# Ternary weights turned by transposing transfers instead of by TensorE, x rows normalised on ScalarE, the weight scale found in one trip, and new orders of work on every engine

## The edit

- The 132 blocks of w1, w3 and w2 are no longer turned by TensorE and copied by VectorE. SyncE issues 26 transposing transfers from SBUF to SBUF: 11 of 128x512 float16 for w1, 11 for w3, and 4 of 128x1408 for w2 (whose rounding and sign now go in 4 pieces of 1365 columns in place of 11). The first exponential waits for the transfers of w1, `yt:0,0` and the first `down` for those of w2.
- The rows of x are normalised by ScalarE (`Identity` with scale and bias) and not by VectorE; GpSimd makes the bias with one more small instruction for each tile.
- The largest magnitude: VectorE puts the row maxima on a diagonal, and one product with ones gives all of them to each partition, where there were a turn and a spreading product.
- The sets of ones for k_stack are steps of their own, the float16 identity goes.
- All five lists are laid anew. (`ADDING` is 0, so the new branch in `sums` isn't taken.)

```diff
 "sp":
-        q:0 x_load:1 k:0 stack:0 k:1 q:1 weight_load:w3,0 q:2 weight_load:w3,1 stack:1 weight_load:w3,2 k:2
-        stack:2 weight_load:w3,3 max_row:0 x_load:2 max_row:1 q:3 k:3 weight_load:w2,0 stack:3 q:4 k:4
...
+        x_load:1 q:0 k:0 stack:0 q:1 weight_load:w3,0 weight_turn:w1,0 k:1 weight_turn:w1,1-2 stack:1
+        weight_load:w3,1 q:2 weight_load:w3,2 weight_turn:w1,3-4 weight_load:w3,3 weight_turn:w1,5-9 k:2
+        max_row:0 weight_turn:w1,10 stack:2 x_load:2 max_row:1 k:3 weight_turn:w3,0 q:3 weight_turn:w3,1
...
 "pe":
-        xt:0,0-2 top_turn:qk top_spread:qk xt:0,3 top_turn:v top_spread:v q:0 k:0 q:1 top_turn:wo k:1 v:0,0-1
-        weight_mean:w1 scores:0,0 q:2 scores:0,1 weight_turn:w1,0-1 k:2 scores:0,2 top_spread:wo q:3 scores:0,3
-        weight_turn:w1,2 v:0,2 weight_turn:w1,3-4 scores:0,4 weight_turn:w1,5-7 max_row:0 scores:1,0 v:0,3
-        weight_turn:w1,8 k:3 scores:1,1 weight_turn:w1,9-10 probs:0,0 scores:1,2 probs:0,1 scores:1,3 probs:0,2
...
+        xt:0,0-3 top_turn:qk top_turn:v q:0 k:0 q:1 top_turn:wo k:1 v:0,0 weight_mean:w1 v:0,1 scores:0,0 q:2
+        scores:0,1 k:2 scores:0,2-3 v:0,2 scores:0,4 q:3 max_row:0 scores:1,0 v:0,3 scores:1,1 k:3 probs:0,0
+        scores:1,2 xt:1,0 probs:0,1 scores:1,3 probs:0,2 scores:1,4 probs:0,3 xt:1,1 max_row:1 scores:2,0
...
 build():
-        t_up = {m: sb(f"{m}_ternary", [P, KC, HIDDEN], F16) for m in ("w1", "w3")}
+        t_up = {m: sb(f"{m}_ternary", [P, KC, TURNED], F16) for m in ("w1", "w3")}
+        diagonal = [yn[:, 0, n * P:(n + 1) * P] for n in range(len(TOPS))]
...
 @block.sync
+            def weight_turn(m, c):
+                sp.wait_ge(ternary_done, HC * WEIGHTS.index(m) + c + 1)
+                if m == "w2":
+                    sp.dma_start_transpose(t_down[:, :, c * P:(c + 1) * P],
+                                           nat[:, c * TURNED:(c + 1) * TURNED]).then_inc(turned[m], 16)
+                else:
+                    sp.dma_start_transpose(t_up[m][:, :, c * P:(c + 1) * P],
+                                           chunk_views(m, c)[1]).then_inc(turned[m], 16)
...
 @block.gpsimd, power():
+                if n == "x":
+                    pool.wait_ge(rstd_done[n], ST * b + i + 1)
+                    pool.tensor_scalar(shift[:, i:i + 1], mean_var[n][:, i, 0:1], rstd[n][:, i:i + 1], -1.0,
+                                       ALU.mult, ALU.mult).then_inc(shift_done, 1)
...
 @block.scalar
+            def norm_x(b, i):
+                act.wait_ge(shift_done, ST * b + i + 1)
+                act.activation(xn[:, i, :], xn[:, i, :], ACT.Identity, bias=shift[:, i:i + 1],
+                               scale=rstd["x"][:, i:i + 1]).then_inc(norm_done["x"], 1)
...
             def exp(s, p):
                 if s == 0 and p == 0:
-                    full(act, ("weight_turn", "w1", HC - 1))
+                    act.wait_ge(turned["w1"], 16 * PIECE["w1"])
...
 @block.vector
-            def norm(n, b, src, dst, i):
-                dve.wait_ge(rstd_done[n], ST * b + i + 1)
-                dve.tensor_scalar(dst, src, mean_var[n][:, i, 0:1], rstd[n][:, i:i + 1],
-                                  ALU.subtract, ALU.mult).then_inc(norm_done[n], 1)
...
+            def on_diagonal(n):
+                if n == 0:
+                    dve.wait_ge(ident_made, 1)
+                dve.wait_ge(rows_found, n + 1)
+                dve.tensor_scalar(diagonal[n], ident[:], scalar(top_rows + n), None, ALU.mult).then_inc(diagonal_made, 1)
...
-            def weight_turn(step):
-                _, m, c = step
-                bank, cols = bank_of(step), P if c < HC - 1 else HLAST
-                src = work[bank][:, 0:256].bitcast(F16).rearrange("p (k c) -> p k c", k=KC)
-                full(dve, step)
...
-                    dve.tensor_copy(t_up[m][:, :, c * P:c * P + cols], src[:, :, 0:cols]).then_inc(work_free[bank], 1)
...
 @block.tensor
             def top_turn(step):
-                bank = open_work(step)
-                n = TOPS.index(step[1])
-                pe.wait_ge(top_rows_done, n + 1)
-                pe.transpose(work[bank][0:1, 0:P], scalar(top_rows + n), ident[:]).then_inc(work_full[bank], 1)
-
-            def top_spread(step):
                 bank = open_work(step)
                 pe.wait_ge(consts_done, 1)
-                emptied(pe, ("top_turn", step[1]))
-                pe.matmul(work[bank][:, 0:1], ones[0:1, :], scalars[0:1, top:top + 1],
+                pe.wait_ge(diagonal_made, TOPS.index(step[1]) + 1)
+                pe.matmul(work[bank][:, 0:P], ones[:], diagonal[TOPS.index(step[1])],
                           start=True, stop=True).then_inc(work_full[bank], 1)
...
-            def weight_turn(step):
...
-                for k in range(KC):
...
-                        src = chunk_views(m, c)[1][:, k * P:(k + 1) * P]
-                        last = pe.transpose(dst[:, k * P:(k + 1) * P], src, ident16[:])
-                last.then_inc(work_full[bank], 1)
```

More of the change, by code:

```diff
@@ L57 @@
 ADDS = 6
+ADDING = 0
 WEIGHTS = ("w1", "w3", "w2")
 PARTS = 4
+PIECE = {"w1": HC, "w3": HC, "w2": ST}
+TURNED = HC * P
 def part(m, j):
@@ new lines @@
+        q:9-10 k:9 max_row:7 stack:9 max_row:8 k:10 down:0,0-1 res_load:1,0 q:11 res_load:1,1 down:0,2 stack:10
+        res_load:1,2 max_row:9 down:0,3 k:11 stack:11 res_load:1,3 q:12-13 k:12 stack:12 max_row:10 k:13
+        max_row:11 stack:13 k:14 max_row:12 q:14 down:1,0 k:15 res_load:2,0 stack:14 down:1,1 res_load:2,1
+        max_row:13 q:15 down:1,2-3 res_load:2,2 stack:15 res_load:2,3 max_row:14-15 res_load:3,0 down:2,0
+        res_load:3,1-2 down:2,1 res_load:3,3 x_load:4 down:2,2-3 down:3,0-3
@@ L97 @@
[L97 to L101, removed]
@@ new lines @@
+        unit:2 weight_round:w1,9-10 probs:0,1-4 probs:1,0 weight_round:w3,0-7 stats_x:2,0-1 probs:1,1
+        weight_round:w3,8 probs:1,2 weight_round:w3,9 probs:1,3 weight_round:w3,10 probs:1,4 ot:0 probs:2,0-4
+        ot:1 probs:3,0-1 weight_round:w2,0 probs:3,2-4 ot:2 stats_x:2,2 probs:4,0 weight_round:w2,1 probs:4,1
+        weight_round:w2,2-3 ot:3 stats_y:0,0 stats_x:2,3 probs:4,2 stats_y:0,1 probs:4,3 stats_y:0,2 probs:4,4
+        probs:5,0 stats_y:0,3 probs:5,1-2 stats_x:3,0-1 ot:4 probs:5,3-4 lin:0,0 probs:6,0 lin:0,1-2 probs:6,1-3
@@ new lines @@
+        lin:0,3 probs:6,4 stats_x:3,2 lin:0,4-6 probs:7,0 ot:5 probs:7,1 lin:0,7 probs:7,2-3 lin:0,8 ot:6
+        probs:7,4 stats_x:3,3 lin:0,9 probs:8,0 lin:0,10 ot:7 probs:8,1 stats_y:1,0-1 probs:8,2-3 stats_y:1,2
+        probs:8,4 probs:9,0 stats_y:1,3 probs:9,1 ot:8 probs:9,2-3 lin:1,0 probs:9,4 lin:1,1-2 probs:10,0-3
+        lin:1,3-4 probs:10,4 ot:9 lin:1,5 ot:10 probs:11,0-2 lin:1,6-8 probs:11,3-4 probs:12,0 lin:1,9
+        probs:12,1 lin:1,10 ot:11 probs:12,2 stats_y:2,0 probs:12,3 stats_y:2,1-3 probs:12,4 probs:13,0-4
@@ new lines @@
+        k:0 weight_sum:w1,2 split:6-7 q:1 weight_sum:w1,3 k:1 norm_x:1,0 wo_split weight_ternary:w1,0 v:0,0
+        weight_ternary:w1,1-2 v:0,1 norm_x:1,1 q:2 norm_x:1,2 weight_ternary:w1,3-6 k:2 weight_sum:w3,0
+        weight_ternary:w1,7 norm_x:1,3 weight_ternary:w1,8 v:0,2 weight_ternary:w1,9-10 max_row:0
+        weight_sum:w3,1 q:3 weight_sum:w3,2 probs:0,0-2 k:3 v:0,3 xt:1,0 max_row:1 probs:0,3-4 xt:1,1
+        weight_sum:w3,3 xt:1,2-3 weight_ternary:w3,0-1 probs:1,0 weight_ternary:w3,2 probs:1,1
@@ new lines @@
+        weight_ternary:w3,3-5 probs:1,2 q:4 weight_ternary:w3,6 weight_sum:w2,0 max_row:2 k:4 probs:1,3 ot:0
+        probs:1,4 weight_ternary:w3,7-8 weight_sum:w2,1 weight_ternary:w3,9-10 weight_sum:w2,2 probs:2,0-1 q:5
+        probs:2,2 weight_sum:w2,3 probs:2,3 max_row:3 probs:2,4 k:5 q:6 norm_x:2,0 ot:1 probs:3,0-2
+        weight_ternary:w2,0 probs:3,3 max_row:4 probs:3,4 q:7 ot:2 k:6 ot:3 v:1,0 weight_ternary:w2,1 probs:4,0
+        weight_ternary:w2,2 v:1,1-2 max_row:5 weight_ternary:w2,3 norm_x:2,1 k:7 norm_x:2,2 v:1,3 probs:4,1
@@ new lines @@
+        xt:2,0 probs:4,2 xt:2,1 norm_x:2,3 xt:2,2 probs:4,3 xt:2,3 probs:4,4 yt:0,0-2 q:8 probs:5,0-1 yt:0,3 k:8
+        ot:4 probs:5,2-3 q:9 max_row:6 gate:0,0 lin:0,0 probs:5,4 gate:0,1 lin:0,1 gate:0,2 lin:0,2 probs:6,0-1
+        gate:0,3 ot:5 lin:0,3 gate:0,4 probs:6,2 lin:0,4 probs:6,3 gate:0,5 probs:6,4 k:9 lin:0,5 max_row:7
+        norm_x:3,0 gate:0,6 q:10 lin:0,6 gate:0,7 probs:7,0-2 lin:0,7 gate:0,8 k:10 ot:6 probs:7,3 lin:0,8
+        max_row:8 norm_x:3,1 gate:0,9 probs:7,4 lin:0,9 gate:0,10 norm_x:3,2 probs:8,0 q:11 probs:8,1 v:2,0
@@ new lines @@
+        probs:8,2 lin:0,10 v:2,1 ot:7 probs:8,3 k:11 norm_x:3,3 probs:8,4 yt:1,0 max_row:9 v:2,2-3 yt:1,1
+        xt:3,0-2 yt:1,2 xt:3,3 probs:9,0-1 q:12 yt:1,3 probs:9,2 ot:8 probs:9,3 gate:1,0 k:12 max_row:10
+        probs:9,4 q:13 lin:1,0 gate:1,1 lin:1,1 gate:1,2 probs:10,0 lin:1,2 probs:10,1 gate:1,3 k:13 max_row:11
+        probs:10,2 lin:1,3 probs:10,3 q:14 gate:1,4 lin:1,4 probs:10,4 gate:1,5 lin:1,5 gate:1,6 ot:9 lin:1,6
```

(116 more changed lines are left out.)

223 lines of the change are left out of this document (60 added, 163 removed).

## The program it belongs to

```python
def ternary_quant(w):
    s = jnp.mean(jnp.abs(w))
    q = jnp.clip(jnp.round(w / s), -1.0, 1.0) * s
    return w + jax.lax.stop_gradient(q - w)

x = L0_attn_x                                  # (4, 512, 512)
qkv = layernorm(x) @ Wqkv                      # Wqkv (512, 1536), 16 heads of 32
scores = q @ k.T * 32 ** -0.5                  # causal mask, softmax
x = x + (softmax(scores) @ v) @ Wo
y = layernorm(x)
h1 = y @ ternary_quant(w1).T                   # w1, w3 (1365, 512)
h3 = y @ ternary_quant(w3).T
x = x + (silu(h1) * h3) @ ternary_quant(w2).T  # w2 (512, 1365)
```

## Where the time went without the edit

| what | value |
|---|---|
| time, median of 3 runs | 602.69 us |
| the profiled execution: its own time | 603.58 us |
| the profiled execution: span of the trace | 601.8 us |
| TensorE (PE) busy | 562.4 us, 93%, 3395 matmuls |
| VectorE (DVE) busy | 392.2 us, 65% |
| ScalarE (ACT) busy | 255.3 us, 42% |
| GpSimd (POOL) busy | 282.5 us, 47% |
| TensorE's mean granted clock | 0.991 of full |

### Profiler output for the unedited kernel

One profiled execution on the slowest core, in us unless ns is written; L12 is line 12 of the kernel. 1 busy time (PEld: TensorE's weight loads), 2 busy tenths in 40 slices (PEclk: granted clock), 3 DMA queues, 4 the chain that ended last, 5 costly groups with the idle time before them and its releaser, 6 DMA issues. The chain is left out here.

```text
span 601.8 us, 9390 instructions
## 1 busy us (share of the span) xinstructions
PE 562.4 (93%) x3395; PEld 271.2 (45%) x3395; DVE 392.2 (65%) x986; ACT 255.3 (42%) x428; POOL 282.5 (47%) x332
## 2 busy tenths in 40 slices
PE   1599779899999999999999999999999999999997
PEld 1245435344554444444455444444454444444443
DVE  7978788978599676654577667553487754363331
ACT  1558659745445264422144354523035653013320
POOL 6005297587451837470163546731606679112320
PEclk9999988999999999999999999999999999999999
DMA  8668438233015202102510210312500001100001
GB/s 332 202 209 229 117 123 231 99 89 106 1 37 158 71 19 54 35 19 71 139 54 1 79 29 19 89 37 80 148 19 2 1 2 41 66 17 19 0 19 52
DMA packets 36098, 46.88 MB, mean 78 GB/s; under 512 B 4650, under 2 KB 25130, under 8 KB 36052
## 3 DMA queue, kind: packets, MB, share of 16 engines
q1 hardware_dynamic: 36052, 46.28, 25.1%
HBM read 33.55 MB, written 12.58 MB: 77 GB/s over the span
## 5 line engine op out<-in xcount | busy, mean ns | idle before, releaser
L1012 PE MATMUL work<-late,w_ternary 128*128 128x512 f16 (+1 forms) x704 | 160.5, 379 | 2.4 <-DVE late L832 1.5
L857 DVE CUSTOM_DVE_ANT_0 masked<-score_bank,mask 128x512 f16<-128x512 f32 (+3 forms) x256 | 111.8, 486 | 43.8 <-PE score_bank L1083 43.2
L672 ACT ACTIVATE early<-prob_bank,scalars 128x512 f32<-128x512 f32 x160 | 100.8, 684 | 83.1 <-PE prob_bank L1105 82.7
L1012 PEld LDWEIGHTS work<-late,w_ternary 128*128 128x128 f16 (+1 forms) x704 | 68.9, 100 | 77.7 <-DVE o_sb L876 2.5
L571 POOL TENSOR_SCALAR_AFFINE_SELECT early<-early 128x640 f32<-128x640 f32 (+2 forms) x96 | 43.5, 484 | 80.1 <-ACT early L672 80.1
L1174 PE MATMUL work<-w_ternary,late 128*128 128x512 f16 (+1 forms) x352 | 78.0, 379 | 0.0
L597 POOL TENSOR_TENSOR late<-late 128x512 f16<-128x512 f32 (+1 forms) x44 | 50.6, 1156 | 46.7 <-ACT late L692 46.6
L893 DVE SCALAR_TENSOR_TENSOR late<-late,work 128x512 f32<-128x512 f32 (+1 forms) x44 | 30.1, 684 | 46.0 <-ACT late L685 46.0
L580 POOL TENSOR_TENSOR early<-early 128x768 f32<-128x768 f32 x32 | 58.0, 1814 | 2.1
L1105 PE MATMUL prob_bank<-q_stack,k_stack 98*128 98x512 f16 (+3 forms) x256 | 51.0, 303 | 4.5 <-ACT early L672 2.1
L1174 PEld LDWEIGHTS work<-w_ternary,late 128*128 128x128 f16 (+1 forms) x352 | 34.2, 98 | 40.4 <-issue 0.6
(11 more groups left out here) (119 smaller groups left out, 816.0 us busy)
## 6 DMA issues: line engine op xcount, KB each, us to landing
xn<-in_L_attn_x SPq DMA_DIRECT2D x16, 256.0 KB, 3.3
q_stack<-q_hi_spill SPq DMA_DIRECT2D x32, 128.0 KB, 2.9
k_stack<-k_hi_spill SPq DMA_DIRECT2D x32, 128.0 KB, 3.1
x_res<-in_L_attn_x SPq DMA_DIRECT2D x12, 256.0 KB, 2.8
out_y<-x_res SPq DMA_DIRECT2D x12, 256.0 KB, 2.0
late<-in_L_ffn_w SPq DMA_DIRECT2D x4, 682.5 KB, 4.5
early<-in_L_ffn_w SPq DMA_DIRECT2D x3, 768.0 KB, 12.4
late<-in_L_ffn_w SPq DMA_DIRECT2D x3, 768.0 KB, 5.8
```

Of the source, the lines that this page charges most:

```text
L672: act.activation(probs[:, u, :], prob_bank[u % 2][:], ACT.Exp, scale=scalar(exp_scale)).then_inc(prob_free, 1)
L857: dve.tensor_tensor_reduce(masked[:, k % 2, 0:n], score_bank[u % 2][:, off:off + n], mask[:, S - n:S], 1.0, LOWEST, ALU.add, ALU.max, row_ ...
L1012: last = pe.matmul(bank, lhs, rhs, start=(n == 0), stop=(n == len(terms) - 1))
```

## On the chip

Change in run time: -0.49%.

The changed kernel takes 599.49 us, the median of 6 runs (598.14 to 600.37), beside 602.3 us before (601.48 to 603.4, 6 runs): a ratio of 0.9951, 95% interval 0.9934 to 0.9968. It is 0.5% faster, 2.8 us by the medians, where 591 us was forecast. The profiled executions took 603.58 us before and 598.99 us after, with spans of 601.8 and 597.2 us, so the traces show a gain of 4.6 us.

The account below looks back on a forecast made before the run. TensorE was taken to bound the kernel from 200 us on, but not alone earlier. 602.7 - 10 (turns) - 2 (start) - 1 (VectorE gaps) + 1.5 (transfers) = 591.2 us; predicted 591 us, between 580 and 605.

Parts of the forecast that it names:

- The turns are worth 10 us on TensorE: Block turns leave TensorE: 11.9 us busy in all, w1's 3.5 counted as 1.5; claimed gain 10 us.
- The start gives 2 us: At the start, ScalarE normalises the x rows TensorE awaits and the weight scale needs one trip; claimed gain 2 us.
- Less work for VectorE closes 1 us of gaps from 75 to 100 us: From 75 to 100 us, VectorE no longer copies turned blocks, which may close 1 us more of the gaps.
- The transfers cost 1.5 us: 26 transfers join the queue bringing stacked q and k; first exponential awaits a landing, stacks wait behind turns; charge 1.5 us.
- way to the other side: Transposing transfers take 8 us each, w1's eleven 88 us, delaying the first exponential; kernel near 630 us; slower: chance 0.15.
- The new order of the lists: All five lists laid anew; the forecast's sum has no term for this.
- the first two terms: Turns taken off TensorE, 10 us, and the faster start, 2 us, both subtracted from the time before.

## Afterwards

### Why the gain was a quarter of the one forecast

The main cause: the 26 transposing transfers hold SyncE's queue for about 1.3 us each, and what TensorE and ScalarE need next stands behind them in that queue. TensorE's busy time fell by 8.9 us (562.4 to 553.5 us) and the start gave 3.9 us more, but between 30 and 200 us TensorE idled 22.0 us in place of 13.9, and that took most of it back. Two runs show that the transfers cost time, and how much. Put into the kernel before with all other lists as they were, they made it 617.54 us, 15 us slower, though TensorE had 11.3 us less to do. Replaced in the changed kernel by plain transfers of the same bytes, whose issues take about half as long, they let it finish in 594.46 us in place of 599.49: some 5 us of the 9 us by which the gain fell short.

The largest single wait is at the first slot of the attention. TensorE stands from 59.6 to 64.9 us, 5.3 us, for the max rows of the slot (its row maxima, two small transfers). They lie in SyncE's list behind five turns of w1, whose issues take 7.1 us, and two transfers of k, 1.0 us, and go out at 62.39 us. In the kernel before they went out at 63.79 us, and TensorE, which still had w1 to turn, waited 1.5 us. The first exponential, which may not start before the last turn of w1 has landed, comes at 66.26 us, where it had come at 68.20. A second wait is 2.6 us for a stack of k behind three more turns. With the max rows and that stack put ahead of the turns, the waits fell to 1.1 and 0.8 us, but the first exponential still came at 66.09 us, and the time of 598.24 us is not clear of 599.49 by its interval. So it is the turns as a whole that hold this stage, not their order against the max rows alone.

- **The turns are worth 10 us on TensorE: nearly right.** Their groups were busy 11.9 us, or 12.3 with four narrower blocks that the forecast left out, and TensorE's busy time fell by 8.9. The turns of w3 stood at 93 to 115 us, where TensorE was busy 79% to 90% and not nearly full. With w1 and w3 turned by TensorE again in the new lists the kernel took 608.63 us against 599.49.
- **The start gives 2 us: mis-sized, in the safe direction.** TensorE is busy 14.21 us in the first 30 us in place of 10.31, so 3.9 us. (Before, it had been busy 13% and 56% of the first two 15 us, not the 10% to 70% given ahead of the forecast.) All of it comes from the x rows, whose wait fell from 14.4 to 8.3 us; the wait for the weights' scale grew from 5.3 to 6.4 us, so the one trip saved none. With only these two parts put into the kernel before, nothing was left of the lead at the end (603.48 us, ratio 0.9999): TensorE led by 2.5 us of busy time at 30 us, by 1.8 at 75 us and by 0.6 at 200 us.
- **Less work for VectorE closes 1 us of gaps from 75 to 100 us: wrong.** VectorE is busy 18.57 us there in place of 21.10, and TensorE 19.72 in place of 19.81. TensorE's waits for VectorE there did fall, from 1.4 to 0.5 us, but the largest wait before was 3.1 us for GpSimd, and waits for ScalarE and for instruction issue came in (1.3 and 1.7 us).
- **The transfers cost 1.5 us: this is the step that failed.** The forecast looked at two averages, 2.9 us to land a plain transfer and a DMA share of 0.53. Landing was not the trouble (3.6 us for a transposing one, so the transposing transfers of 8 us each, which the forecast had as its way to the other side, did not come). What counted was the issue: 1.27 us of the queue for each of the 22 of w1 and w3, in a list where the first slots' transfers wait in order. TensorE's waits for transfers rose from 2.0 to 8.3 us, and its idle time from 30 to 150 us by 4.8 us, three times what was charged, though not all of it need be the transfers'; with plain transfers the changed kernel took about 5 us less. Put into the kernel before, the transfers alone cost 15 us, with one wait of 11.4 us for the max rows. The forecast had named the danger (the first exponential waiting for a landing, stacks waiting behind turns) and not its price.
- **The new order of the lists was put at nothing; 3.2 us more are lost from 150 to 200 us.** TensorE idles 3.3 us there, where it had idled 0.1. It waits for VectorE:

```profile
PE work L1020 <- DVE xt_lo L857: 1.2, 1, 1.2
PE score_bank L1085 <- DVE row_max L882: 1.1, 2, 0.8
PE work L1030 <- DVE yn L792: 0.8, 1, 0.8
```

  Each of the five kernels with the new lists that were traced has 46.66 to 46.67 us busy in that stretch and these same waits, with plain or transposing transfers and with w1 and w3 turned on TensorE alike. So it doesn't come from how w1 and w3 are turned. All five have the new lists, and in all five w2 goes by transfers and in 4 pieces, so which of these it comes from is not shown; the lists were not tried alone.

As terms: 601.8 - 8.9 - 3.9 + 8.0 + 0.1 = 597.1 us, within rounding the span of the trace, 597.2; the forecast had the first two terms at 12, and 1.5 less 1 in place of the third.

The clock adds nothing to the difference between before and after: the mean granted clock is 0.991 in both. It moved, though. Before it fell to 0.89 from 75 to 100 us; after it falls to 0.77 from 60 to 75 us, behind the stand at 60 us, and with plain transfers, where that stand is shorter, the mean was 0.996.

Still open: how the 5.3 us at the first slot divide between the issue of transposing transfers and the DMA engines filled by w3's loads. With plain transfers five in a row took nearly as long (6.63 against 7.1 us), as two of the issues were long. Loads of w3 moved away from the turns were not tried. Open too is how much of the 8.0 us the queue explains. In the traces, plain transfers gave back 1.8 us of it, and the max rows and the stack put ahead gave back 2.5 us. With w1 and w3 turned by TensorE, and the queue free of 22 transfers, TensorE idled 23.4 us from 30 to 200 us, no less than 22.0, in lists not laid for that.

### What to carry to other kernels

Work that moves off the bounding engine onto a transfer queue is paid in that queue's order. Count the issue time of each new transfer, add it in front of every transfer that stands behind it in the list, and look for the first one that another engine waits for; here the landing time and the mean DMA share did not show it. A lead at the start can be lost in the next stages, as 1.9 of 2.5 us were here by 200 us: test such a part alone before counting it to the end. When a stage has two limits close behind one another, as the max rows and the landing of w1 here, removing one moves the wait to the other.

### What the runs showed of the hardware

- A transposing transfer of 128x512 float16 from SBUF to SBUF holds the engine that issues it for a median of 1.27 us on SyncE and 1.21 us on ScalarE; one of 128x1408 holds it for 1.3 to 1.8 us. A plain transfer of 128 KB to the stacks takes 0.43 us, and a plain one in the transposing ones' pieces 0.66 to 0.72 us.
- Its transfer is not slow: issued by SyncE it lands in a median of 3.6 us, where the plain copy of the same pieces took 4.7 us. Issued by ScalarE, between 38 and 65 us, it took a median of 6.2 us. The Trainium skill, in Advanced Engine Details and Errata, X-Bar Transpose (TRN2), says that transposing DMAs are as fast as regular ones; of the landing of those issued by SyncE the traces agree, of the issue they show nearly twice the time of a plain one in the same pieces, and three times that of one to the stacks.
- In the stretch with a DMA share of 1.09 some plain issues stretched: of five in a row, 6.63 us in all, two took 1.98 and 2.57 us, against a median of 0.72 us. The trace doesn't show what held them.
